# A five-layer graph network on one core: blocks of nodes ranked on chip by tile count, and each pair's GRU cell and next table rows moved into the gather pass

## The chip, the core and the metric

The kernel runs on 1 of the 8 cores of a Trainium2 chip. The metric is the device time in microseconds, the median of three runs. Engines in the profile: PE (TensorE matmul), PEld (TensorE weight load), DVE (VectorE), ACT (ScalarE), POOL (GpSimd), SP (SyncE).

## What is computed

6250 nodes with 128 features `x`, and 100,000 edges sorted by `dst`, of which `src` is uniform and `dst = 6250*u**2` is crowded at low node numbers. Four graph layers are applied with residuals and normalisation. The change concerns layer 0, a gated graph network with 4 steps:

```python
etypes = argmax(edge_feat, axis=1)                 # 4 edge types
h = layernorm_relu(x)
for _ in range(4):
    # message of an edge: row (src, etype) of a table of h @ W_edge[t].T + b_edge[t]
    a = segment_sum(table[src, etype], dst)        # per destination node
    h = gru_cell(a, h)   # r, z = sigmoid(..), n = tanh(..), h' = (1-z)*n + z*h
```

The next table needs the new `h` of every node, and the next step's gathers may read any row of the table. Layer 1 aggregates `edge_attr_128` by `src` (sum, max, count); that work rides inside the four gather passes of layer 0. Layers 2 and 3 are relational convolutions with gather passes of their own (four more).

## The kernel before

Features lie on the 128 partitions and nodes on the free axis, in 49 blocks of 128 nodes, padded to 50 and taken as `STEPS = 25` pairs of `PAIR = 256` columns. In the preparation the edges are put into tiles of 128 so that a tile holds edges of one destination block only; there are `T = 832` tiles. `block_dst` gives the block of each tile.

A gather pass of layer 0 is a loop over `GROUPS_T = 208` steps of `G = 4` tiles, in source turns of 8 steps. POOL issues one indirect DMA for a tile (`gather_pool`, L915), which fetches 128 table rows into one of 16 message slots. ACT copies the indices for two steps at a time (`gather_act`, L928) after PE has used the slots that they will refill. PE multiplies messages by one-hot matrices (`gather_pe`, L938), and DVE adds the sums to the columns of the block (`add_sum`, L970) and makes the next one-hot (`one_hot`, L952). In the same steps `agg_pe`, `agg_act` and `agg_dve` treat a tile of edge attributes in 12 stages; every engine signals each step and waits for the other two engines' step before its next one, so that the engines go in step. After the 208 steps come 12 flush steps without gathers.

After a pass comes the stage `gru(table)`: for each of the 25 pairs PE makes six gate products (L1239 to L1242), ACT two sigmoids (L1262) and a tanh (L1268), DVE five vector operations (L1278 to L1293), and, except after the last pass, PE two table products (L274), DVE two evacuations (L283) and SP one store of 512 KB (L288) into `table4`. The next pass begins when that stage has ended on all engines, since each stage is a `Block`, which they enter and leave together. Sequence: pass, GRU, four times over.

The order of the work is the program's own order on each engine; nothing is scheduled by a planner. `stepped` unrolls a loop and peels its first turns.

Of the kernel before, what the change touches and what calls it, by code (L numbers as in the profile page):

```python
# [23 lines left out]
F32 = mybir.dt.float32  # L24
# [40 lines left out]
SRC_BITS, LO_BITS = 13, 8  # L65
LO_AT, E4_AT, E3_AT, E16_AT = 13, 21, 23, 25
# [27 lines left out]

def cut(i, n):

    return slice(i, i + n) if isinstance(i, int) else bass.ds(i, n)
# [7 lines left out]
def blocks_of(nc, eng, table, i):  # L105
# [3 lines left out]
        skip_runtime_bounds_check_because="it is how many of the BLOCKS blocks begin at or before the tile, less one")  # L109
    return values  # L110


def build(nc, a, out):
# [16 lines left out]
    with ctx:  # L130
# [3 lines left out]
        table4 = nc.dram_tensor("table4", [NP * T4, D], F32, kind="Internal").ap()  # L134
# [18 lines left out]
        block_src = sb("block_src", [1, T], I32)  # L153
        attr_count = sb("attr_count", [P, NB])
# [22 lines left out]
        t_dma = [sem("t_dma0", 16), sem("t_dma1", 16)]  # L177
# [99 lines left out]
        def table_dve(v, i, s, bias, width):  # L277
            v.wait_ge(t_mm.sem, t_mm.at(i + 1))
            if not first(i, 2):
                v.wait_ge(t_dma[s].sem, (i - s) * 8 + t_dma[s].base)  # L280
# [5 lines left out]
        def table_store(eng, i, s, table, width):  # L286
            eng.wait_ge(t_ev.sem, t_ev.at(i + 1))
            eng.dma_start(table.rearrange("(b p r) d -> p b (r d)", p=P, r=width // D)[:, cut(2 * i, 2), :],  # L288
                          bufs["rows"][:, s, :, :]).then_inc(t_dma[s].sem, 16)
# [19 lines left out]
        l0 = ctx.enter_context(ExitStack())  # L309
        gate_w = sb("gate_w", [P, 10, P], F32, l0)  # L310
# [142 lines left out]
        with ExitStack() as ph:  # L453
            addr_src = sb("addr_src", [P, EC], I32, ph)
            lo_src = sb("lo_src", [P, EC], F32, ph)
            with ExitStack() as ph2:
# [23 lines left out]
                small_i = sb("small_i", [P, BLOCKS], I32, ph2)  # L480
                tot = sb("tot", [P, 4], F32, ph2)
# [41 lines left out]
                def first_act(act):  # L523
# [3 lines left out]
                    def x_copy(b, s):  # L527
                        act.wait_ge(s_tp.sem, b + 1)
                        act.activation(xT[:, cut(b * P, P)], ps[:, s, 0:P], ACT.Copy).then_inc(s_tpc.sem, 1)
# [7 lines left out]
                    def stage(i, s):  # L537
# [3 lines left out]
                        if not first(i, 1):  # L541
                            table_store(act, i - 1, 1 - s, table4, T4 * D)
# [3 lines left out]
                    table_store(act, STEPS - 1, (STEPS - 1) % 2, table4, T4 * D)  # L546
# [37 lines left out]
                with nc.Block() as block:  # L584
# [84 lines left out]
                    def _(pe):  # L669
                        pe.wait_ge(s_const.sem, 13)  # L670
                        for o in range(2):
# [8 lines left out]
                            nc.tensor.matmul(ps[0:BLOCKS, 3, 0:1], lhsT=strict[0:BLOCKS, 0:BLOCKS],  # L680
                                             rhs=tot[0:BLOCKS, 0:1], start=True, stop=True).then_inc(s_colp.sem, 1)
                            pe.wait_ge(s_after.sem, o + 1)

# [12 lines left out]
                    def _(v):  # L696
# [14 lines left out]
                        chain(v.memset(place[:], 0.0))  # L711
                        v.wait_ge(s_const.sem, 13)

# [1314 lines left out]
```

## Time and profile before

| | us |
|---|---|
| median of 3 runs (12 us apart at most) | 13495.93 (13482.91 to 13496.51) |
| profiled execution, first to last instruction | 13505.4 |
| POOL busy, DVE busy, PE busy | 8270.1, 7297.3, 8623.3 |
| mean busy of L915, 6656 gathers in 8 passes | 993 ns |

The first 2495 us prepare the edge lists. The four passes and GRU stages of layer 0 take from 2495 to 7531 us, and the other layers the rest. Instructions that only issue, load registers or wait are not counted as busy, so an engine can be taken without being busy: "issue" in a row is idle time that no other engine ended. PEclk is the granted TensorE clock, 1.00 for 2.4 GHz and 0.50 for 1.2 GHz, and a mean of the two in between.

### The profile page before, as it was taken

To read this page: it belongs to the slowest core of one execution; us is meant where nothing else is said; L and a number is where in the kernel's file an instruction comes from. 1 tells how busy PE (TensorE), PEld (TensorE's weight loads), DVE (VectorE), ACT (ScalarE), POOL (GpSimd) and SP (SyncE) were. 2 spreads that over 40 slices of the span, in tenths; PEclk is the share of its full clock that TensorE was granted. 3 is DMA by queue.
4 is the path that set the end of the run, shared out by engine and by line. 5 is a ranking of instruction groups with operands and counts; after the bars stand their busy time and mean duration, and the time that the engine had idled before them with its cause. 6 is when DMAs were issued, how large, how long until landed. Compare 5 with 4: busy or idle time off the path is not lost. (4 is left out here: it accounts for less than half of the span.)

```text
span 13505.4 us, 177321 instructions
## 1 busy us (share of the span) xinstructions
PE 8623.3 (64%) x35222; PEld 6271.1 (46%) x35223; DVE 7297.3 (54%) x25750; ACT 2527.8 (19%) x9343; POOL 8270.1 (61%) x8440
## 2 busy tenths in 40 slices
PE   0200158477877887777877686667966666666666
PEld 0100057366666666665666563224744423432433
DVE  9700665466666666666666425774034454444444
ACT  0100012133333333333333231000100020002000
POOL 1777777777567737773777005774067716773776
PEclk9855555566666676677666789999955555555555
DMA  4100333222322232223223001112012242225222
GB/s 174 23 28 0 88 95 95 65 62 63 62 71 61 62 71 62 63 64 70 64 63 61 4 16 39 50 51 34 20 48 52 52 129 87 52 52 179 52 52 54
DMA packets 507412, 841.41 MB, mean 62 GB/s; under 512 B 198917, under 2 KB 333817, under 8 KB 481370
## 3 DMA queue, kind: packets, MB, share of 16 engines
q0 software_dynamic: 264704, 488.83, 15.9%
q1 hardware_dynamic: 235466, 335.56, 7.5%
q10 hardware_dynamic: 6800, 13.11, 0.3%
q14 instruction: 406, 3.33, 0.1%
q8 instruction: 36, 0.59, 0.0%
HBM read 555.82 MB, written 280.97 MB: 62 GB/s over the span
## 5 line engine op out<-in xcount | busy, mean ns | idle before, releaser
L915 POOL DMA_INDIRECT msg<-table,idx_now x6656 | 6610.5, 993 | 4096.6 <-ACT idx_now L928 2205.5
L938 PE MATMUL ps<-oh,msg 128*128 128x128 f32 (+1 forms) x13312 | 4585.6, 459 | 2808.1 <-DMA msg<-table,idx_now 2270.5
L938 PEld LDWEIGHTS ps<-oh,msg 128*128 128x128 f32 x13312 | 2919.2, 282 | 4417.7 <-DMA msg<-table,idx_now 3378.6
L970 DVE TENSOR_TENSOR big<-ps,big 128x128 f32 (+1 forms) x6656 | 2124.7, 319 | 3046.3 <-PE ps L938 1692.1
L928 ACT ACTIVATE idx_now<-idx 128x8 int32 (+1 forms) x840 | 174.4, 208 | 4942.9 <-PE ps L938 4679.7
L958 DVE TENSOR_SCALAR oh<-iota,node,w 128x128 f32<-128x128 f32 (+1 forms) x3344 | 1041.8, 388 | 55.5 <-issue 55.3
L660 POOL DMA_INDIRECT edge_list<-word_now,addr_now x784 | 809.1, 1032 | 274.5 <-issue 235.3
L849 POOL DMA_INDIRECT attr_rows<-big,addr_now x784 | 793.6, 1012 | 294.2 <-issue 235.3
L952 DVE TENSOR_TENSOR oh<-iota,node 128x512 f32<-128x512 f32 x836 | 575.3, 689 | 449.6 <-issue 222.5
L1082 ACT ACTIVATE sorted<-ps 128x259 f32<-128x259 f32 x832 | 321.8, 387 | 2281.9 <-PE ps L1128 1834.8
L351 PE MATMUL ps<-rel_th,rel_oh 128*128 128x19 bf16 x832 | 57.8, 184 | 1069.0 <-DVE rel_th L392 1055.5
L1118 PE MATMUL ps<-perm,ar 128*128 128x128 f32 x1664 | 572.0, 442 | 3.9 <-DVE attr_count L1191 3.3
L351 PEld LDWEIGHTS ps<-rel_th,rel_oh 128*128 128x128 bf16 x832 | 38.3, 107 | 1089.2 <-DVE rel_th L392 680.4
L1114 PE MATMUL ps<-aoh,ar 128*128 128x128 f32 x1664 | 543.9, 424 | 0.0
L1128 PE MATMUL ps<-back,last 128*128 128x129 f32 x1664 | 475.7, 383 | 0.8 <-DVE big L1184 0.7
L1128 PEld LDWEIGHTS ps<-back,last 128*128 128x128 f32 x1664 | 429.7, 313 | 2.6 <-DVE big L1184 2.4
L1118 PEld LDWEIGHTS ps<-perm,ar 128*128 128x128 f32 x1664 | 397.4, 293 | 5.5 <-DVE attr_count L1191 4.5
L386 ACT ACTIVATE rel_ohT<-ps 128x512 f32<-128x512 bf16 x208 | 124.2, 597 | 1473.1 <-PE ps L372 1470.2
L1114 PEld LDWEIGHTS ps<-aoh,ar 128*128 128x128 f32 x1664 | 397.1, 293 | 0.0
L1115 PEld LDWEIGHTS ps<-ones,aoh 128*128 128x128 f32 x1664 | 396.7, 293 | 0.0
L363 PE MATMUL ps<-rel_inv,rel_ohT 128*128 x1664 | 385.4, 378 | 15.6 <-issue 15.6
L363 PEld LDWEIGHTS ps<-rel_inv,rel_ohT 128*128 128x128 f32 x1664 | 378.0, 332 | 29.0 <-issue 28.9
(272 smaller groups left out, 13438.5 us busy)
## 6 DMA issues: line engine op xcount, KB each, us to landing
msg<-table,idx_now POOLq DMA_INDIRECT x6656, 2.5
table<-z_rows SPq DMA_DIRECT2D x100, 1024.0 KB, 3.9
attr_rows<-big SPq DMA_DIRECT2D x52, 1032.0 KB, 26.0
ar<-attr_rows SPq DMA_DIRECT2D x832, 64.5 KB
big<-in_edge_attr SPq DMA_DIRECT2D x48, 1024.0 KB
table<-table_rows SPq DMA_DIRECT2D x75, 512.0 KB, 2.8
table<-big ACTq DMA_DIRECT2D x25, 512.0 KB, 3.5
edge_list<-word_now,addr_now POOLq DMA_INDIRECT x784
```

Of the source, the lines that this page charges most:

```text
L363: last = nc.tensor.matmul(rel_out(4 + s % 2)[:, k, :], lhsT=bufs["rel_ohT"][:, s % 2, k, :], rhs=rel[:, ds(blocks[k] * RT, RT)], start=Tru ...
L660: g.indirect_dma_start(edge_list, bass.IndirectOffsetOnAxis(ap=addr_now[0:parts, s, j:j + 1], axis=0), word_now[0:parts, s, j:j + 1], None ...
L849: g.indirect_dma_start(attr_rows, bass.IndirectOffsetOnAxis(ap=addr_now[0:parts, s, j:j + 1], axis=0), rows_now[0:parts, s, j, :], None).t ...
L915: g.indirect_dma_start(bufs["msg"][:, s, :], None, table, bass.IndirectOffsetOnAxis(ap=bufs["idx_now"][:, h, s % HALF:s % HALF + 1], axis=0))\
L938: last = nc.tensor.matmul(sum_of(q, k, width), lhsT=bufs["msg"][:, q * G + k, :], rhs=bufs["oh"][:, (q % 2) * G + k, :], start=True, stop= ...
L952: v.tensor_tensor(bufs["oh"][:, (q % 2) * G:(q % 2 + 1) * G, :], iota[:, 0:width].unsqueeze(1).to_broadcast([P, G, width]), code[:, cut(g ...
L958: last = v.tensor_scalar(bufs["oh"][:, (q % 2) * G + k, :], iota[:, 0:width], code[:, cut(g * G + k, 1)], weight[:, cut(g * G + k, 1)], AL ...
L970: v.tensor_tensor(at, sum_of(q, k, width), at, ALU.add).then_inc(g_add.sem, 1)
L1114: mm(dve_bank[:, SUM:SUM + P], lhsT=ar[:, at(3, 8), 0:D], rhs=one, start=True, stop=True)
L1115: last = mm(dve_bank[:, CNT:CNT + 1], lhsT=one, rhs=ones[:, 0:1], start=True, stop=True)
L1118: mm(act_bank[:, FEAT:FEAT + P], lhsT=ar[:, at(6, 8), 0:D], rhs=bufs["perm"][:, at(6, 4), :], start=True, stop=True)
L1128: last = mm(dve_bank[:, PICK:PICK + P + 1], lhsT=bufs["last"][:, at(11, 4), :], rhs=bufs["back"][:, at(11, 2), :], start=True, stop=True)
```

## The change

1. The preparation ranks the 49 destination blocks by tile count, fewest first, with the last (partial) block kept last (`below`, `pos_of`, `block_at`). Columns on chip are now in rank order; the tables in DRAM and the output keep the node order. Every store of a block's rows therefore loads its place into a register (`places_of`, a TENSOR_LOAD) and is one DMA for a block, not one for a pair.
2. The stage `gru` is gone. Its work on pair `j` is done within turn `j + LEAD` (`LEAD = 3`, a turn has 8 steps) of the pass, in pieces at fixed steps of the turn: PE gates at steps 1 and 2, ACT at 2, 4 and 6, DVE at 3 and 5, table products at 6 and 7, evacuations at 7 and at 0 of the next turn, stores by SP at step 2 of the next. Pairs 23 and 24 come in the flush, which grows from 12 to 16 steps and one more for the last evacuation.
3. New table rows go into the other of two tables, since the pass still reads the first.
4. `sumT` is cleared pair by pair after its GRU, by DVE, in place of a whole memset at the start of passes 2 to 4. `walked` peels 5 turns in place of 2. Buffers are single in place of double.

The core of the diff (the waits for `table=False` are left out here):

```diff
+        def gru_pe(pe, u, s, turn, table):
+            j = turn - LEAD
+            if s == 1:
+                pe.wait_ge(g_add.sem, g_add.at(done * G))
+                ...
+                for k in range(2):
+                    o = ps[:, 6, k * PAIR:(k + 1) * PAIR]
+                    nc.tensor.matmul(o, lhsT=gate_w[:, k, :], rhs=a_, start=True, stop=False)
+                    last = nc.tensor.matmul(o, lhsT=gate_w[:, 3 + k, :], rhs=h_, start=False, stop=True)
+                last.then_inc(r_mm.sem, 1)
+            if s == 2:
+                ...
+                nc.tensor.matmul(ps[:, 7, 0:PAIR], lhsT=gate_w[:, 2, :], rhs=a_, start=True, stop=True)
+                nc.tensor.matmul(ps[:, 7, PAIR:2 * PAIR], lhsT=gate_w[:, 5, :], rhs=h_, start=True, stop=True)\
+                    .then_inc(r_nm.sem, 1)
+            if table and s in (6, 7):
+                if s == 6:
+                    pe.wait_ge(h_ready.sem, h_ready.at(j + 1))
+                nc.tensor.matmul(ps[:, s, :], lhsT=bufs["h_now"][:, (s - 6) * P:(s - 5) * P], rhs=edge_w,
+                                 start=True, stop=True).then_inc(f_mm.sem, 1)
...
+        def gru_dve(v, s, turn, table):
+            ...
+            if s == 5:
+                v.wait_ge(r_n.sem, r_n.at(j + 1))
+                v.tensor_tensor(t1, hT[:, col(j)], nn, ALU.subtract).then_inc(r_d.sem, 1)
+                ...
+                v.tensor_tensor(bufs["h_now"][:], nn, t2, ALU.add).then_inc(h_ready.sem, 1)
+                v.tensor_scalar(sumT[:, col(j)], iota[:, 0:PAIR], 0.0, None, ALU.mult)
+            if table and s == 7:
+                rows_out(j, 0)
+
+        def gru_sp(sp, j, table):
+            sp.wait_ge(f_ev.sem, f_ev.at(j * 2 + 2))
+            to = table.rearrange("(b p r) d -> p b (r d)", p=P, r=T4)
+            blocks = places_of(nc, sp, block_at, j * 2, 2)
+            for k in range(2):
+                sp.dma_start(to[:, ds(blocks[k], 1), :].rearrange("p o f -> p (o f)"), bufs["rows"][:, k, :])\
+                    .then_inc(f_dma.sem, 16)
...
                     def _(pe):
-                        def step(u, s):
+                        def step(u, s, turn):
                             if known(u, 0):
                                 gather_pe(pe, u, s % TURN)
                             agg_pe(pe, u, s)
-
-                        stepped(pe, AU, 8, step, peel=2)
-                        for s in range(FLUSH):
-                            step(AU + s, s)
+                            gru_pe(pe, u, s, turn, more)
+
+                        walked(pe, AU, FLUSH, step, LEAD + 2)
...
-            gru(part < 3)
+            gru_over(more)
```

On PE, within the loop of a pass, at the border of two steps. The names: `ps<-ident,scan` to `ps<-back,last` end the attribute work of a step, `ps<-oh,msg` are the next step's four gather products. Before:

```order
L1124 MATMUL ps<-node,permb 128x1
L1126 MATMUL ps<-ident,scan 128x128
L1128 MATMUL ps<-back,last 128x129
L932 REGISTER_ALU
L934 REGISTER_ALU
L938 MATMUL ps<-oh,msg 128x128 x4
```

Now, after step 1 of a turn:

```order
L1192 MATMUL ps<-node,permb 128x1
L1194 MATMUL ps<-ident,scan 128x128
L1196 MATMUL ps<-back,last 128x129
L1314 ISA
L1319 ISA
L1319 MATMUL ps<-big,gate_w 128x256
L1320 REGISTER_ALU
L1320 MATMUL ps<-hT,gate_w 128x256
L1319 MATMUL ps<-big,gate_w 128x256
L1320 MATMUL ps<-hT,gate_w 128x256
L1000 REGISTER_ALU
L1002 REGISTER_ALU
```

Four gate products stand between a step's attribute work and the next gather products; two more stand so after step 2, and one table product each after steps 6 and 7.

On DVE, after step 5 of a turn, between the attribute work (`attr_count`) and the next step's one-hot (`oh<-iota,node`):

```order
L1259 TENSOR_TENSOR attr_count<-ps,attr_count 128x1
L1380 ISA
L1380 TENSOR_TENSOR t<-hT,nn 128x256
L1382 TENSOR_TENSOR t<-rz,t 128x256
L1387 REGISTER_ALU
L1388 TENSOR_TENSOR h_now<-nn,t 128x256
L1389 REGISTER_ALU
L1389 TENSOR_SCALAR big<-iota 128x256
L1020 ISA
L1020 TENSOR_TENSOR oh<-iota,node 128x512
```

These three vector operations and the clearing of the pair's sums (`big<-iota`) came from the GRU stage and from the start of the next pass; before, L952 followed `attr_count` with nothing between.

## Rows read from the trace of the kernel before

**Rows 1.** Windows over layer 0: window, length, busy (instructions) by engine, PEclk, DMA share, GB/s

```profile
2495.40:3610.80 1115.40, 854.48 (x4440) 738.50 (x4441) 751.82 (x3423) 400.69 (x1719) 851.92 (x832) 0.65 0.26 62
3610.80:3646.00 35.20, 27.45 (x141) 22.91 (x140) 23.73 (x117) 13.26 (x50) 0.00 (x0) 0.60 0.29 16
3646.00:3773.00 127.00, 115.41 (x399) 74.48 (x397) 84.49 (x175) 41.74 (x101) 0.00 (x0) 0.99 0.26 99
3777.30:4884.80 1107.50, 881.50 (x4437) 755.40 (x4437) 740.23 (x3417) 400.63 (x1719) 854.18 (x832) 0.63 0.26 61
4884.80:5057.00 172.20, 147.34 (x541) 100.60 (x540) 109.25 (x301) 53.93 (x150) 0.00 (x0) 0.87 0.28 81
5057.00:6150.90 1093.90, 837.38 (x4438) 726.77 (x4439) 738.73 (x3421) 400.12 (x1719) 840.63 (x832) 0.66 0.27 63
6150.90:6321.30 170.40, 145.11 (x539) 99.39 (x539) 108.36 (x296) 53.92 (x150) 0.07 (x2) 0.88 0.27 81
7414.80:7531.50 116.70, 100.31 (x439) 80.69 (x439) 77.25 (x245) 53.86 (x149) 0.04 (x1) 0.84 0.10 6
```

**Rows 2.** Waits in a pass, 3000 to 3500 us: who waited for whom, total, times, longest

```profile
PEld ps L938 <- DMA msg<-table,idx_now: 135.2, 172, 2.8
POOL msg L915 <- issue: 107.0, 351, 0.3
...
DVE oh L952 <- issue: 36.2, 12, 3.3
```

**Rows 3.** Timeline of ACT, one copy of gather indices: start, length, idle before

```profile
3091.14 0.21 ACT L928 ACTIVATE idx_now<-idx 128x8 int32 x1 [2.47 <-PE ps L938]
```

**Rows 4.** Timeline of POOL, gathers 440 and 448 of the first pass

```profile
3088.99 0.98 POOL L915 DMA_INDIRECT msg<-table,idx_now  x1 [0.30 <-issue]
...
3099.33 0.94 POOL L915 DMA_INDIRECT msg<-table,idx_now  x1 [0.30 <-issue]
```

**Rows 5.** Groups of the GRU stages: shapes, count | busy us, mean ns | idle before

```profile
L274 PE MATMUL ps<-gate_w,h_now 128*128 128x512 f32 x300 | 150.4, 624 | 33.9 <-DVE h_now L1293 33.2
L1239 PE MATMUL ps<-big,gate_w 128*128 (+1 forms) x400 | 125.5, 396 | 7.4 <-PEq L1317 4.5 <-DVE t L1281 1.6
L283 DVE TENSOR_TENSOR table_rows<-ps,edge_bias 128x512 f32<-128x512 f32 x150 | 96.6, 686 | 49.9 <-PE ps L274 49.9
L1262 ACT ACTIVATE rz<-ps,b_rz 128x256 f32<-128x256 f32 x200 | 83.4, 467 | 204.0 <-PE ps L1242 179.7 <-DVE h_now L1293 24.3
L1241 PE MATMUL ps<-big,gate_w 128*128 (+1 forms) x200 | 60.4, 384 | 0.0
L1268 ACT ACTIVATE nn<-t,b_ih 128x256 f32<-128x256 f32 x100 | 50.8, 508 | 63.2 <-DVE t L1281 63.2
L1278 DVE SCALAR_TENSOR_TENSOR t<-ps,b_hh,rz 128x256 f32<-128x256 f32 x100 | 48.3, 483 | 75.6 <-ACT rz L1262 75.6
L1285 DVE TENSOR_TENSOR t<-hT,nn 128x256 f32<-128x256 f32 x100 | 41.8, 418 | 18.5 <-ACT nn L1268 18.5
L1262 ACT ACT_TABLE_LOAD x1 | 1.3, 1283 | 2.3 <-PEq L1317 2.3
```

**Rows 6.** Windows: 20 us and 5 us of the first pass, at either clock

```profile
3020.60:3040.80 20.20, 18.32 (x85) 16.18 (x86) 14.72 (x70) 6.34 (x28) 15.77 (x15) 0.51 0.24 59
3042.50:3047.60 5.10, 3.00 (x22) 2.41 (x22) 4.52 (x22) 1.88 (x8) 4.17 (x4) 1.00 0.25 64
```

**Rows 7.** Timelines of DVE and POOL, one one-hot and the gather beside it

```profile
3024.70 0.68 DVE L952 TENSOR_TENSOR oh<-iota,node 128x512 f32<-128x512 f32 x1
3024.75 1.46 POOL L915 DMA_INDIRECT msg<-table,idx_now  x1 [0.30 <-issue]
```

**Rows 8.** Windows of later layers: a pass without attribute work, the second stage of `table_16`

```profile
9840.00:10885.00 1045.00, 645.26 (x1646) 411.87 (x1646) 461.47 (x1649) 21.25 (x102) 791.62 (x832) 0.50 0.22 52
12226.30:12405.70 179.40, 117.79 (x468) 41.51 (x468) 79.70 (x145) 76.31 (x178) 0.04 (x1) 0.64 0.77 295
```

**Rows 9.** Groups of DVE, 1000 to 2495 us: the first instruction after the preparation

```profile
L875 DVE MEMSET node<- 128x4 f32 x1 | 0.1, 62 | 665.6 <-DMA words<-edge_list 665.6
```

More of the change, by code:

```diff
@@ L92, in stepped, with walked @@
         step(i, i % unroll)
+def walked(eng, total, flush, step, peel):
+    for u in range(peel * TURNS):
+        step(u, u % TURNS, u // TURNS)
+    with eng.Fori(0, total // TURNS - peel) as q:
+        for s in range(TURNS):
+            step(q * TURNS + (peel * TURNS + s), s, q + peel)
+    for u in range(total, total + flush):
+        step(u, u % TURNS, u // TURNS)
 def cut(i, n):
@@ L109, in blocks_of, with places_of @@
         skip_runtime_bounds_check_because="it is how many of the BLOCKS blocks begin at or before the tile, less one")
+    return values
+def places_of(nc, eng, table, i, n, most=NB - 1):
+    _, values = nc.values_load_multi_w_load_instructions(
+        table[0:1, cut(i, n)], [eng.engine], min_val=0, max_val=most,
+        skip_runtime_bounds_check_because="it is a permutation of the blocks, whose last ones keep their places")
     return values
@@ new lines, in gru_act @@
+        def gru_act(act, s, turn):
+            j = turn - LEAD
+            if not live(j):
+                return
+            if s == 2:
+                act.wait_ge(r_mm.sem, r_mm.at(j + 1))
+                if not first(j, 1):
+                    act.wait_ge(h_ready.sem, h_ready.at(j))
+                for k in range(2):
+                    last = act.activation(bufs["rz"][:, k, :], ps[:, 6, k * PAIR:(k + 1) * PAIR], ACT.Sigmoid,
+                                          bias=b_rz[:, k:k + 1])
+                last.then_inc(r_rz.sem, 1)
+            if s == 4:
+                act.wait_ge(r_t2.sem, r_t2.at(j + 1))
+                act.activation(bufs["nn"][:], bufs["t2"][:], ACT.Tanh, bias=b_ih[:, 2:3]).then_inc(r_n.sem, 1)
+            if s == 6:
+                act.wait_ge(h_ready.sem, h_ready.at(j + 1))
+                act.activation(hT[:, col(j)], bufs["h_now"][:], ACT.Copy).then_inc(r_cp.sem, 1)
@@ L1314, in build @@
             with ExitStack() as own:
+                more = part < 3
                 gather_bufs(own)
                 agg_bufs(own)
+                gru_bufs(own)
                 with nc.Block() as block:
@@ L1319, in _ @@
                     def _(sp):
-                        stepped(sp, AU, 8, lambda u, s: agg_sp(sp, part, u, s))
+                        to = table4[(part + 1) % 2]
+                        def step(u, s, turn):
+                            agg_sp(sp, part, u, s)
+                            if more and s == 2:
+                                gru_sp(sp, turn - (LEAD + 1), to)
+                        walked(sp, AU, 0, step, LEAD + 2)
+                        if more:
+                            for j in range(AU // TURNS - LEAD - 1, STEPS):
+                                gru_sp(sp, j, to)
+                            sp.wait_ge(f_dma.sem, f_dma.at(STEPS))
                     @block.gpsimd
                     def _(g):
-                        gather_pool(g, table4)
+                        gather_pool(g, table4[part % 2])
                     @block.scalar
```

252 lines of the change are left out of this document (138 added, 114 removed).

## The prediction, made before the changed kernel was run

> **What bounds the kernel now.** I read the windows by stage first, then the waits inside a pass, then the timelines of POOL and ACT, then the groups of the GRU stage. A pass of layer 0 has POOL issuing 832 gathers in 1093.9 to 1115.4 us [rows 1]. POOL is busy 840 to 854 us of that, and each gather has 0.30 us before it that waits for nothing (107.0 us over 351) [rows 2]: 832 x 0.30 = 250 us, and 250 + 852 fills the pass. So POOL's issue is the bound, one gather in about 1.33 us, a step of four in 5.33 us, a turn of eight steps in 42.7 us. PE waits for messages (135.2 us in 500) [rows 2], and is idle 23% of the pass. Then POOL stands still for 166.5 us (3610.8 to 3777.3), 172.2 and 170.4 us, and 116.7 us pass after the last gather until layer 1 begins [rows 1]: 626 us in all, 35 us of each being the flush with its change of stage and the rest the 25 GRU pairs.
>
> How much may the engines lag before POOL feels it? ACT copied the indices for gather 448 at 3091.14 [rows 3], and POOL reached that gather at 3099.33, 8.0 us after the copy was done, although the half turn of POOL had begun only at 3088.99 [rows 4]. So a lag of up to 8 us in PE or ACT costs POOL nothing, as long as it is made up. The existing hiccup, 3 us once in a turn where DVE stands at the loop's head (12 times in 500 us) [rows 2], disappears in that.
>
> **What goes.** The three gaps and the tail, 509.1 + 116.7 = 625.8 us, shrink to a longer flush. From the last gather to the GRU's start it is 35.2 us, about 3.3 us of them leaving and entering a block (my reading of the break between them): 32. In the flush the pieces of pair 23 fall among steps that still have attribute work; I take +4 us. Pair 24 begins one step later than the attribute work ends and is a bare chain, with durations of the stage [rows 5]: PE gates of step 1, (125.5 + its twin's 122.8)/100 = 2.5 us; two sigmoids 0.84; t1 and t2 0.91; tanh 0.51; three operations 1.27; two table products 150.4/75 = 2.0; two evacuations 1.3; with some 2 us of handing over between engines 11.5 us. Then 4.3 us from the last evacuation to the next pass's first gather, as now (3773.0 to 3777.3) [rows 1]; the store's landing lies in it. A backlog of PE at the pass's end, 5 us. Together 57 us in place of 170: 509.1 - 3 x 57 = 338 us gained. The tail has no table: 32 + 4 + 8.2 + 1 + 4 = 49 in place of 116.7: 68 us. Sum of what goes: 406 us. The bounds of the new gap: 48 us if pair 23 hides and there is no backlog; 75 us if every flush step goes at the low clock.
>
> **What comes into the pass.** PE gets, in each of 25 turns, gates 1.255 + 1.228 + 0.604 + 0.600 us and table products 2.0 us, 5.7 us in all, measured at a clock of 0.99 [rows 1, 5]; at half the clock twice that, 11.4. At the low clock a step of PE takes 18.32/20.2 x 5.33 = 4.8 us, at the full clock 3.00/5.1 x 5.33 = 3.1 us [rows 6]. A turn with GRU therefore needs 8 x 4.8 + 11.4 = 50 us of PE at the low clock and 30.5 at the full one, against POOL's 42.7. It fits if the full clock is there for 37% of the time; now it is 30% (0.65 = 0.5 + 0.5 x 0.30) [rows 1]. PE's full clock came, in the rows, where PE had no holes: 0.99 in the GRU stage with PE 91% busy. When PE lags behind the gathers, its holes (the waits for messages) go, so I expect the clock to be granted more often, and take 0.70 to 0.80. Within a turn the lag peaks after step 2: at the low clock 5.0 + 2.4 less twice 0.5 of slack, 6.4 us, inside the 8. I put stalls of POOL at 0.1 us a turn, 10 us over 4 passes; the bounds are 0 and the rival below.
>
> DVE gets 0.9 us in step 3, 1.27 and the clearing (about 0.3) in step 5, and two evacuations of 0.69: 4 us in a turn of 42.7, of which it is busy 28.9 now (740/1107.5 x 42.7) [rows 1, 5]. It has room. ACT gets 1.9 us and is busy 36%. The exchange of tables for sigmoid and tanh was made once in the whole layer (1 load against 200 sigmoids) [rows 5], although copies lie between: no loads come in.
>
> DVE has a second hold on POOL. The gather that began 0.05 us into a one-hot took 1.46 us in place of 0.94 [rows 7]: it was held until the one-hot's end. The one-hot of the later passes (a scalar operation with one tensor) costs nothing of that: 791.62/832 = 0.951 us a gather against 854.18/832 = 1.027 here [rows 1, 8], 0.076 x 32 = 2.4 us a turn. I put that down to the operations with two tensors from SBUF: one-hot 0.69, scan 0.42 and difference 0.29, eight times, 11.2 us in a turn. The GRU brings three of them (L1285 and its two followers), 1.27 us: 2.4 x 1.27/11.2 = 0.27 us a turn, over 100 turns 27 us. Bounds: 0 if they fall between POOL's writes, 1.27 x 100 = 127 us if each is paid in full.
>
> This is where the Trainium skill (SBUF — State Buffer, section "Who interferes with whom") bears on it: it says that an instruction with two SBUF inputs contends with GpSimd, and that copies and scalar operations that run in a two-port mode do too. By the first half the trace agrees. By the second the clearing of the sums would be a fourth such operation, and the sum would be 6 us longer; the passes with scalar one-hots at 0.951 us [rows 8] speak against it, so I leave it out.
>
> **Smaller edits.** The ranking adds some dozen tiny operations to DVE before the first scatter, on the path: +3 us (bounds 0 and 8). The copy of x through a register, and the first table's stores by ACT, lie beside POOL's scatters, behind which DVE then waits 665.6 us [rows 9]: nothing, and it would take more than that to show. The memsets of `sumT` (5.4 us by the windows' memset of that shape, my reading of the timeline) go from three passes, but POOL started beside them: nothing. SP's register load before each store of `table_16` and of the output stands in a loop that waits for the stores to land; the stage has its DMA engines 77% busy [rows 8]. For 100 + 25 stores at 0.04 us net: +5 us; bounds 0 and 125 x 0.25 = 31. The stores of 512 KB a turn in the pass raise the DMA share from 0.26 by about 0.03, and messages may land later, which the 8 us cover.
>
> **The sum.** 13505.4 - 406 + 10 + 27 + 3 + 5 = 13144 us on the profile's span. The median of the runs lies 9.5 us below that span, so 13135 us.
>
> **The rivals.** (a) The clock does not rise above today's share. For it: it is 0.50 through the whole later pass with PE 62% busy [rows 8], and in 20 us of this pass with PE 91% busy [rows 6]. Then PE needs 8 x (0.7 x 4.8 + 0.3 x 3.1) + 0.7 x 11.4 + 0.3 x 5.7 = 34.3 + 9.7 = 44.0 us a turn, 1.3 over POOL's; over 100 turns +130, less 10 of stalls counted: 13255. (b) The flush is slow: low clock, instructions fetched in line for 17 steps, the chain of pair 24 at half speed. 90 us a gap, 80 for the tail: +33 x 3 + 31 = +130: 13265. (c) Slower than before: PE is left at the low clock for good once the gates stand between its steps. PE then sets the pass with 50 us a turn, 7.3 over, 730 us in all, 13135 + 720 = 13855. It decides from an excess of 3.6 us a turn on (365/100), that is, if the full clock is there less than 14% of a pass. Against it are 0.99 in the GRU stage and 0.63 to 0.66 in every pass [rows 1]. For TensorE's clock the Trainium skill (TensorE: Matmul & The Clock Gate, section "What's actually happening") says that the gate follows how busy PE has been; by that (c) can't last, for a PE that is the bound has no holes. The trace's GRU stages agree. (d) The change doesn't do what it says: some wait in the new chain, whose buffers are single, keeps the pieces of a pair from meeting their steps, and ACT, which waits in order, copies the indices late by more than 8 us. Each piece is waited for a step or more after it was made, so it would need a lag of a whole step; half a step a turn, 2.6 us, would give +260: 13395.
>
> **How the numbers follow.** Forecast 0.68 (own range 13080 to 13210), (a) 0.13, (b) 0.08, (c) 0.03, (d) 0.05, and 0.03 for a gain above 430 us, with gaps of 48 us and no price in the pass (13060). The range 13060 to 13300 holds the forecast's whole spread, (a) and (b). 0.2% is 27 us, about what runs of this kernel can tell from no change. Faster by more than that is all but (c) and the outer part of (d): 0.95; within 0.02; slower 0.03.
>
> **What would show it.** In the changed profile: POOL's mean per gather 1.03 to 1.04 us in the four passes, and gathers from 2498 us on with gaps of about 57 us; PEclk in a pass above 0.70; no waits of POOL for the index copy beyond a few us a pass; passes of 1100 to 1115 us. It is wrong if a pass is longer than 1150 us, with PE over 90% busy (a, c) or with ACT or DVE waiting for gate products (d); or if a gap is over 75 us (b).

## The result, and the profile of the changed kernel

The changed kernel takes 13102.24 us (median of 4 runs, 13093.61 to 13109.05) against 13496.22 us (4 runs, 13482.91 to 13500.68): a ratio of 0.971, with an interval of 0.9696 to 0.9724, or 394 us. The prediction was 13135 us with a range of 13060 to 13300. The profiled execution spans 13097.7 us against 13505.4.

The windows over the same stretches as in [rows 1] and [rows 8] (window, length, busy time and instructions of PE, PEld, DVE, ACT and POOL, PEclk, DMA share, GB/s):

```profile
2498.90:3595.20 1096.30, 849.95 (x4801) 715.45 (x4801) 823.79 (x3602) 437.05 (x1811) 832.84 (x832) 0.76 0.28 72
3595.20:3645.20 50.00, 35.62 (x175) 26.13 (x175) 34.09 (x147) 16.28 (x60) 0.01 (x1) 0.77 0.32 45
3645.20:4737.60 1092.40, 861.92 (x4802) 724.85 (x4802) 805.31 (x3595) 435.96 (x1809) 839.15 (x832) 0.75 0.28 74
...
5925.90:7017.40 1091.50, 849.06 (x4711) 728.68 (x4711) 782.38 (x3547) 435.24 (x1809) 838.22 (x832) 0.73 0.25 62
...
10419.20:10736.90 317.70, 186.14 (x568) 74.16 (x567) 157.50 (x248) 94.91 (x228) 0.00 (x0) 0.51 0.44 169
11783.80:11986.00 202.20, 124.32 (x468) 41.59 (x468) 79.62 (x145) 76.48 (x178) 0.00 (x0) 0.56 0.67 262
13031.50:13097.70 66.20, 41.06 (x118) 21.97 (x117) 27.82 (x70) 9.81 (x26) 0.00 (x0) 0.60 0.33 56
```

A pass now holds some 360 PE instructions more than in [rows 1] and is shorter, 1096.3 and 1092.4 us against 1115.4 and 1107.5; the clock granted to PE in it rose from 0.65 and 0.63 to 0.76 and 0.75. The gap of 166.5 us is 50.0. The second stage of `table_16` is 202.2 us long against 179.4 in [rows 8], with its DMA share down from 0.77 to 0.67. Here is the whole span, by the same boundaries in both traces (from a pass's first gather to the end of its last):

| stretch | before | after | difference | forecast |
|---|---|---|---|---|
| start to first gather | 2495.4 | 2498.9 | +3.5 | +3 |
| four passes of layer 0 | 4410.4 | 4371.2 | -39.2 | +37 |
| three gaps between them | 509.1 | 147.3 | -361.8 | -338 |
| tail and start of layer 1 | 784.4 | 713.6 | -70.8 | -68 |
| the two stages of `table_16` | 474.5 | 520.0 | +45.5 | +4 |
| after the last gather | 54.1 | 66.2 | +12.1 | +1 |
| layers 1 and later, the rest | 4777.5 | 4780.5 | +3.0 | 0 |

The last column sums to -361 and the measured one to -408. The waits between 3000 and 3500 us in the changed kernel (who waited for whom: total, times, longest), which answer to [rows 2]:

```profile
PEld ps L1006 <- DMA msg<-table,idx_now: 128.2, 151, 2.1
POOL msg L983 <- issue: 108.8, 357, 0.3
...
POOL msg L983 <- ACT idx_now L996: 7.6, 25, 0.3
```

POOL still issues without a pause: 0.30 us before each gather, and the wait for the index copy is never longer than that, so it is the same 0.3 us under another name. The groups between 2498 and 7062 us (shapes, count, busy us, mean ns, idle before), three of the GRU's pieces inside the pass:

```profile
L1319 PE MATMUL ps<-big,gate_w 128*128 (+1 forms) x400 | 168.8, 515 | 0.0
L1347 ACT ACT_TABLE_LOAD x1 | 1.3, 1283 | 0.0
L1380 DVE TENSOR_TENSOR t<-hT,nn 128x256 f32<-128x256 f32 x100 | 41.1, 411 | 2.3 <-ACT nn L1352 2.3
```

The gate product costs 515 ns in the pass, at a granted clock of 0.73 to 0.76, against 396 in the stage of its own [rows 5], at 0.84 to 0.99; one load of ACT's table serves all four passes, as assumed.

**Inside a gap.** The timeline of the first gap (start, length, engine, line, what, idle before) shows pair 24's chain, after its first 3 us almost alone on the engines:

```profile
3630.19 0.60 PE L1319 MATMUL ps<-big,gate_w 128*128 128x256 f32 x2
3632.12 0.84 ACT L1347 ACTIVATE rz<-ps,b_rz 128x256 f32<-128x256 f32 x2 [1.61 <-PE ps L1320]
3634.25 0.51 ACT L1352 ACTIVATE nn<-t,b_ih 128x256 f32<-128x256 f32 x1 [1.30 <-DVE t L1377]
3639.70 0.69 DVE L1363 TENSOR_TENSOR table_rows<-ps,edge_bias 128x512 f32<-128x512 f32 x1 [1.01 <-PE ps L1334]
3645.19 1.33 POOL L983 DMA_INDIRECT msg<-table,idx_now  x1 [50.03 <-ACT idx_now L996]
```

From the last gather's end (3595.2) to the first gate product 35.0 us; the chain 3630.19 to 3640.39, 10.2 us; from there to the next gather 4.8 us.

**What holds a gather.** POOL's mean gather (its busy time over 832) fell from 1.024, 1.027, 1.010 and 1.010 us in the four passes to 1.001, 1.009, 1.007 and 1.007. To see why, I took every gather, with what it lasted beyond 0.944 us and which DVE instruction ran 0.25 us after its start, and summed by that instruction. The collision itself looks as in [rows 7]. The changed kernel's timelines of DVE and POOL:

```profile
3893.07 0.68 DVE L1020 TENSOR_TENSOR oh<-iota,node 128x512 f32<-128x512 f32 x1
3893.12 1.45 POOL L983 DMA_INDIRECT msg<-table,idx_now  x1 [0.30 <-issue]
```

The gather's excess of 0.51 us ends with the one-hot (3893.75), if it is counted from 0.12 us after the gather's start.

| over the four passes, us (gathers met) | before | after |
|---|---|---|
| beside a one-hot | 199 (545) | 136 (465) |
| beside the scan | 29 | 36 |
| all that gathers last beyond 0.944 us | 248 | 208 |

The passes are shorter by those 40 us, and by nothing else. A gather held by a one-hot can also be told by its end: its excess ends 0.127 us before the one-hot's recorded end if it is counted from the gather's own start (the last section has the rows). Counted so, one-hots held 141, 152, 120 and 122 gathers in the four passes before, 535 in all, and 108, 109, 113 and 128 now, 458 in all, for a mean of 0.38 us before and 0.31 now. If one-hots and gathers met by chance alone, the four passes would lose about 86 us to one-hots (my estimate: 832 one-hots, each with 0.52 us in which it can hold a gather, for half of that on the mean, and a gather every 1.31 us). Both kernels lie above that, the changed one by less. That the GRU's pieces, coming at several steps of a turn, shift DVE's steps against POOL's is my reading of it, not shown by itself. The GRU's own operations cost little: counted by the end, L1380 held 42 gathers for 6.7 us in the four passes, L1382 15 for 2.4, and the clearing of the sums (L1389) 19 for 1.1.

**The stores.** The timeline of ACT in the second half of `table_16`'s loop (one entry for each block's evacuation), in the first stage of the kernel before:

```profile
11099.88 1.08 ACT L1862 ACTIVATE z_rows<-ps 128x512 f32<-128x512 f32 x2 [1.20 <-DMA table<-z_rows]
11102.84 1.09 ACT L1862 ACTIVATE z_rows<-ps 128x512 f32<-128x512 f32 x2 [1.69 <-DMA table<-z_rows]
11105.30 1.09 ACT L1862 ACTIVATE z_rows<-ps 128x512 f32<-128x512 f32 x2 [1.17 <-DMA table<-z_rows]
```

and in the second stage of the changed kernel:

```profile
11899.73 1.09 ACT L1976 ACTIVATE z_rows<-ps 128x512 f32<-128x512 f32 x2 [1.82 <-DMA table<-z_rows]
11902.90 1.09 ACT L1976 ACTIVATE z_rows<-ps 128x512 f32<-128x512 f32 x2 [1.88 <-DMA table<-z_rows]
11906.01 1.08 ACT L1976 ACTIVATE z_rows<-ps 128x512 f32<-128x512 f32 x2 [1.84 <-DMA table<-z_rows]
```

Two blocks take 5.42 us before and 6.28 after. Over the second half of either stage a block takes 2.73 us before and 3.15 after, 0.42 us more; for 50 stores 21 us, against 22.6 and 22.8 measured for the two stages. The evacuation waits for the landing of the store two blocks earlier, and that store now begins with a register load. In this loop each block had a store of its own before too, so the load is all that is new. After the last gather, the chain of the changed kernel (first its shares by line, then start, length and piece):

```profile
by line: SPq L2121 25.2%; SPq L130 17.7%; issue 14.3%; DMA out_dram<-o_nat 5.0%; SPq L91 1.9%; PE ps L2075 1.8%; ACT o_nat L2104 1.7%; PE ps L2069 1.0%; DVE o_fin L2093 0.7%; DVE o_st L2089 0.6%; SPq L2115 0.5%; ACTq L2103 0.0%
...
13063.72 0.48 SPq L130
13064.36 0.33 SPq L2121
13064.88 0.33 SPq L2121
13065.71 0.48 SPq L130
```

SP's own queue sets the pace: a load of the places (L130) 0.48 us, two stores (L2121) at 0.33 each, and with what lies between 1.99 and 1.69 us a pair in turn, 1.84 on the mean. Before, PE and DVE set it.

### The profile page after: what moved, and what is told of

Read it like the earlier page. It is cut to its first block and busy times, and to the rows that moved or that the text cites. A ratio compares the mean times of both kernels' runs of the same rounds, so it can differ in the third digit from the quotient of the medians.

```text
span 13097.7 us, 176633 instructions
## 1 busy us (share of the span) xinstructions
PE 8251.2 (63%) x35232; PEld 5933.1 (45%) x35233; DVE 7276.9 (56%) x25858; ACT 2519.7 (19%) x9344; POOL 8233.6 (63%) x8440
## 5 line engine op out<-in xcount | busy, mean ns | idle before, releaser
L1006 PE MATMUL ps<-oh,msg 128*128 128x128 f32 (+1 forms) x13312 | 4342.7, 437 | 2769.4 <-DMA msg<-table,idx_now 2323.7
L1006 PEld LDWEIGHTS ps<-oh,msg 128*128 128x128 f32 x13312 | 2748.8, 263 | 4427.2 <-DMA msg<-table,idx_now 3380.1
L1038 DVE TENSOR_TENSOR big<-ps,big 128x128 f32 (+1 forms) x6656 | 2116.7, 318 | 2824.4 <-PE ps L1006 1698.1
L1186 PE MATMUL ps<-perm,ar 128*128 128x128 f32 x1664 | 506.8, 397 | 7.4 <-DVE big L1252 4.9
L1182 PE MATMUL ps<-aoh,ar 128*128 128x128 f32 x1664 | 478.3, 379 | 0.0
L1196 PE MATMUL ps<-back,last 128*128 128x129 f32 x1664 | 422.9, 346 | 0.0
L307 DVE COPY table_rows<-ps 128x128 f32<-128x128 f32 (+1 forms) x100 | 37.7, 419 | 654.8 <-PE ps L1797 494.4
L1196 PEld LDWEIGHTS ps<-back,last 128*128 128x128 f32 x1664 | 378.2, 277 | 2.4 <-issue 2.1
L1186 PEld LDWEIGHTS ps<-perm,ar 128*128 128x128 f32 x1664 | 344.8, 256 | 9.1 <-DVE big L1252 5.7
```

What stands on the lines that cost most here:

```text
L1006: last = nc.tensor.matmul(sum_of(q, k, width), lhsT=bufs["msg"][:, q * G + k, :], rhs=bufs["oh"][:, (q % 2) * G + k, :], start=True, stop= ...
L1038: v.tensor_tensor(at, sum_of(q, k, width), at, ALU.add).then_inc(g_add.sem, 1)
L1182: mm(dve_bank[:, SUM:SUM + P], lhsT=ar[:, at(3, 8), 0:D], rhs=one, start=True, stop=True)
L1186: mm(act_bank[:, FEAT:FEAT + P], lhsT=ar[:, at(6, 8), 0:D], rhs=bufs["perm"][:, at(6, 4), :], start=True, stop=True)
L1196: last = mm(dve_bank[:, PICK:PICK + P + 1], lhsT=bufs["last"][:, at(11, 4), :], rhs=bufs["back"][:, at(11, 2), :], start=True, stop=True)
```

## The experiments

Six of the eight kernels are edits of the changed kernel, experiment 5 is that kernel itself, and experiment 3 is the kernel before with one part of the change. The first four ran on one chip, where the kernel before took 13520.4 us (median of 7), the last four on another, with 13510.3 us (7).

**1. SP's register loads ahead of the waits.**

```diff
         def table_store(eng, i, s, table, width):
-            eng.wait_ge(t_ev.sem, t_ev.at(i + 1))
             to = table.rearrange("(b p r) d -> p b (r d)", p=P, r=width // D)
             blocks = places_of(nc, eng, block_at, i * 2, 2)
+            eng.wait_ge(t_ev.sem, t_ev.at(i + 1))
```

and so in the stores of `table_16` and of the output.

> The changed kernel, with SP's register loads of block places issued ahead of the semaphore waits of the stores (table_16, output, tables of layer 2) in place of behind them; the stores are the same. Theory A: the changed kernel's two table_16 stages (317.7 and 202.3 us against 295.1 and 179.4) and its end after the last gather (66.2 against 54.1) are longer because each store waits for a register load first, in loops that wait for the store to land: the stages return to about 295 and 180, the end to about 57, and the whole is 50 us faster than the changed kernel, about 13050. Rival: the stores themselves are slower because their places are scattered and each goes by a register address: the stages stay at 317 and 202, the time at 13100.

13071.5 us (13066.5 to 13085.04), 0.9671 [0.9655, 0.9687]; the changed kernel on the other chip has 0.9703 (experiment 5), so the edit brings 0.0032 x 13520 = 43 us. Windows over the two stages of `table_16` and the end:

```profile
10433.20:10728.60 295.40, 178.25 (x567) 72.34 (x566) 157.60 (x248) 94.83 (x228) 0.00 (x1) 0.55 0.48 182
11773.60:11952.10 178.50, 115.10 (x468) 39.20 (x467) 79.70 (x145) 76.30 (x178) 0.00 (x0) 0.63 0.76 296
12998.60:13064.70 66.10, 37.93 (x118) 20.26 (x117) 27.75 (x70) 9.79 (x26) 0.00 (x0) 0.68 0.33 56
```

Both stages are back at the time of before (295.1 and 179.4 us), DMA share too. So their 45 us were the register load on the way from the evacuation to the store's landing, and not the stores' scattered places; the load costs nothing in time in which SP waits anyway. The end keeps its 66 us: there SP has no such time, and the order of load and wait is all the same to it.

**2. One-hots as four scalar operations.**

```diff
-                v.tensor_tensor(bufs["oh"][:, (q % 2) * G:(q % 2 + 1) * G, :], ...
+                for k in range(G):
+                    last = v.tensor_scalar(bufs["oh"][:, (q % 2) * G + k, :], iota[:, 0:width],
+                                           code[:, cut(g * G + k, 1)], None, ALU.is_equal)
+                last.then_inc(g_oh.sem, 1)
```

> The changed kernel, with the one-hot of layer 0's passes made by four scalar comparisons (one SBUF input each, as in the later passes) in place of one comparison of two tensors. Theory B: what lengthens gathers from 0.944 to 1.00 us is DVE's operations with two SBUF inputs, the one-hot for two thirds of it (30 to 35 us of about 50 in a pass, by overlap in the trace): the mean gather goes to about 0.965 us, each pass to about 1056 us, and the whole is 130 to 150 us faster, about 12960. Rival: DVE, 75% busy in a pass, gets 0.4 us more a step and with PE's lag makes POOL wait: no gain, or a loss of up to 50 us.

13059.69 us (13040.85 to 13068.34), 0.9661 [0.9645, 0.9677], by the same reckoning 57 us of gain, less than half of the 130 to 150 expected. Windows over the first two passes, and the waits between 4000 and 4500 us, in the second:

```profile
2496.60:3568.70 1072.10, 836.39 (x4800) 704.94 (x4801) 863.90 (x4217) 437.29 (x1811) 808.60 (x832) 0.77 0.30 74
3619.70:4716.70 1097.00, 771.45 (x4810) 675.52 (x4811) 849.71 (x4219) 430.94 (x1810) 812.38 (x832) 0.77 0.30 73
```

```profile
PE ps L1006 <- DVE big L1038: 166.1, 60, 8.8
...
DVE oh L1021 <- issue: 55.6, 12, 5.4
...
POOL msg L983 <- ACT idx_now L996: 28.2, 23, 2.9
```

The first pass gains 28 us against experiment 5's repetition of the changed kernel, at a mean gather of 0.972 us. In the second pass POOL's busy time is nearly as low, but it stands still 18 times in 26 turns, for 36.8 us in all: PE waits for DVE, DVE for nothing that the profile shows (once a turn, 4.6 us on the mean and 5.4 at most), and POOL in the end for the index copy, up to 2.9 us. The swap gives DVE three instructions more a step; I take it that the slack of 8 us that [rows 3, 4] showed is used up here. So the hold by the two-tensor one-hot is real, but it is not all of the gather's excess: beside the scan 11 to 19 us a pass remain, beside the GRU's two operations 4 to 5, and beside the new scalar one-hots 5 to 7.

**3. The ranking alone**, with the GRU in a stage of its own as before (the stage's functions and the pass's block loop taken from the kernel before, `FLUSH = 12`).

> One part alone: the ranking of blocks with its register loads and split stores, but the GRU as a stage after each pass as in the kernel before. Theory C: the ranking costs (3 us in the preparation, 45 us in table_16, 12 at the end, and about 0.4 us a store in the three GRU stages where it can be hidden by DVE's work) and gives nothing: about 13560 us; its passes are 1094 to 1115 us long as before. Rival: the shorter first two passes of the changed kernel (1096 and 1092 against 1115 and 1108) come from the ranked order of the tiles: then its passes are 1091 to 1096 us long and the time about 13520.

13577.44 us (13555.57 to 13582.25), 1.0043 [1.0026, 1.006]. Windows over the second pass, its gap, and the first stage of `table_16`:

```profile
3763.60:4870.80 1107.20, 883.47 (x4440) 757.95 (x4441) 741.55 (x3421) 400.79 (x1719) 853.88 (x832) 0.63 0.26 61
4870.80:5041.80 171.00, 143.66 (x538) 98.00 (x536) 108.45 (x296) 53.91 (x150) 0.03 (x1) 0.89 0.26 80
10882.00:11197.00 315.00, 183.70 (x567) 75.83 (x566) 157.81 (x248) 94.71 (x228) 0.02 (x1) 0.52 0.45 170
```

The ranking by itself costs 57 us by the medians, and 51 of them show in the profile: +19.9 and +19.5 us in the two stages of `table_16`, +11.8 at the end. It brings nothing by itself: gaps and clock are those of before, and the passes (1100.8, 1107.2, 1105.1 and 1089.0, 4402 us in all) nearly so. The first pass, though, is as short here as in the changed kernel (1096.3), and the third is 11 us longer than before, so a single pass proves little. One-hots held 562 gathers in the four passes, for 199 us against 202 before (counted by the end) and 144 in the changed kernel. The profiled execution was the fastest of the four, 22 us below their median, and where the others spent these 22 us isn't known.

**4. More work for PE in each turn**: the sigmoid gates' products made twice, the table products three times.

```diff
-                for k in range(2):
+                for k in (0, 1, 0, 1):
...
+                for _ in range(3):
+                    last = nc.tensor.matmul(ps[:, s, :], lhsT=bufs["h_now"][:, (s - 6) * P:(s - 5) * P], rhs=edge_w,
+                                            start=True, stop=True)
```

> The changed kernel with more PE work in each turn: the sigmoid gates are computed twice and each table product three times, with the same result, 6.5 us more a turn at the full clock. Theory D: the clock is granted as PE's holes go, and POOL stays the bound: PEclk in a pass rises from 0.75 to 0.85 to 0.95, passes stay within 15 us of 1092, the whole is at most 60 us slower. Rival (prediction's rival a): the share of the full clock stays, PE needs 50 us a turn and sets the pass: 100 turns x 7 = 700 us slower.

13150.56 us (13138.23 to 13161.19), 0.9729 [0.9712, 0.9745]. Windows over the second pass and the gap behind it:

```profile
3655.50:4748.80 1093.30, 907.34 (x5161) 742.80 (x5161) 804.96 (x3591) 434.86 (x1809) 839.90 (x832) 0.81 0.30 73
4748.80:4809.20 60.40, 46.82 (x217) 32.25 (x215) 35.45 (x152) 16.39 (x60) 0.04 (x1) 0.84 0.27 38
```

The passes are as long as without it (4363 us in all), though PE is busy 907 us instead of 862: the granted clock rose again, to 0.80 and 0.81 in the first three passes. (The fourth, without table products, has 0.73 here as in the changed kernel.) Nearly the whole price, 35 us by the ratios, is paid in the gaps, 11 us each against experiment 5. In the second pass, then, 0.63 without the GRU's pieces, 0.75 with them, 0.81 with these too: the clock gives back most of what the added work costs. Rival (c), a PE left at the low clock for good once it has more to do, goes the other way from all three.

**5. The changed kernel again**, unaltered, as the yardstick of the second chip.

> The changed kernel once more, unaltered, on the chip of the three beside it. Theory C: the 39 us by which its four passes were shorter than before's are partly chance of where DVE's operations fall against POOL's gathers: its four passes lie between 1088 and 1102 us with a sum of 4360 to 4395, so that about 10 us of the 39 come and go; the stages of table_16 (317, 202) and the gaps (50, 48, 49) repeat within 2 us. Rival: all four passes repeat within 2 us, and the gain is the change's own.

13109.76 us (13101.43 to 13116.21), 0.9703 [0.9687, 0.9719]. Passes of 1100.7, 1091.0, 1093.2 and 1094.2 us, 4379 in all against 4371; experiment 1, whose edit doesn't touch the passes, has 4385. So the sum of the passes varies by 14 us from one execution to the next, while gaps and `table_16` repeat within 2.5. The one-hots beside gathers cost 32.1 and 33.6 us in the first two passes, against 28.8 and 34.3 in the first profile and 49.7 and 60.4 before. Where the 39 us lie shows better pass by pass. The first three passes together take 3280, 3285 and 3286 us in these three traces, 3272 in experiment 4, and 3317 before and 3313 in experiment 3, where the GRU isn't in them: 27 to 37 us. The fourth, which has the gate products but no table products, gained nothing that shows (1091.5, 1094.2 and 1098.6 against 1093.6 and 1089.0). The gain is thus seen in three traces against two, and its size is known to some 10 us.

**6. Six more two-tensor operations a turn on DVE.**

```diff
+                for k in range(3):
+                    v.tensor_tensor(bufs["spare"][:, k, :], hT[:, col(j)], iota[:, 0:PAIR], ALU.subtract)
```

ahead of the GRU's operations at step 3 and at step 5.

> The changed kernel with six more DVE operations with two SBUF inputs a turn (128x256, 0.42 us, results unused), three in step 3 and three in step 5. Theory B: such an operation costs POOL by where it falls against the start of a gather; by the ratio of the prediction (2.4 us for 11.2) 2.5 us more of them cost 0.54 us a turn, 54 us in all; by what the GRU's own three cost in the changed kernel (1.2 to 2.6 us a pass for 1.27 us a turn) 10 to 20 us. Rival, every such microsecond is paid: 250 us. Rival, none of it is (the hold comes from something else): 0.

13265.77 us (13262.14 to 13277.65), 0.9819 [0.9802, 0.9835]: 156 us more than experiment 5. The passes take 4519.6 us, 141 more. The timelines of DVE and POOL at step 5 of a turn:

```profile
4018.78 1.08 DVE L1384 TENSOR_TENSOR spare<-hT,iota 128x256 f32<-128x256 f32 x3
4018.82 2.20 POOL L983 DMA_INDIRECT msg<-table,idx_now  x1 [0.30 <-issue]
4019.78 0.41 DVE L1385 TENSOR_TENSOR t<-hT,nn 128x256 f32<-128x256 f32 x1
4020.23 0.43 DVE L1387 TENSOR_TENSOR t<-rz,t 128x256 f32<-128x256 f32 x1
```

One gather stood behind four operations: 2.20 us less 0.94 is 1.26, and 4018.82 + 0.12 + 1.26 = 4020.20, where the fourth (L1385) ends. Each of the two runs of three met a gather in 23 of 25 turns of the second pass, for 26.6 and 19.5 us, 1.0 us a run; the pass grew by 44. None of the numbers on record was right: 0.56 us paid for each us of such work lies between the ratio's share of the prediction (0.21) and full price. An operation alone may fall between two gathers' starts; a run as long as the distance of two gathers (1.1 to 1.4 of 1.3 us) hardly can, and then it is paid nearly from where the gather meets it to its end.

**7. The first two together.**

> Both edits that gained: register loads ahead of the waits, and scalar one-hots in layer 0. The gains lie in different stages and add: 45 + 66, 110 us under the changed kernel on the same chip; POOL waits for the index copy at step 4 of some turns as in the run with scalar one-hots alone, since DVE then sets the pass (0 to 40 us a pass, by chance).

13005.7 us (12999.76 to 13008.26), 0.9623 [0.9607, 0.9639]: 104 us under experiment 5. Passes of 1073.2, 1096.2, 1077.0 and 1073.6 us, stages of `table_16` 292.9 and 180.0. The gains add up, and the stalls of the second pass are there again (18, 35.4 us).

**8. A mix**: the one-hots for steps 4, 5 and 6 of a turn, made at steps 3 to 5 beside the GRU's work, stay as they were, the other five are scalar; register loads ahead of waits; the output's places loaded once for two pairs, each block of a pair stored by another queue (SP and ACT).

```diff
+            if weight is None and q % 8 not in (4, 5, 6):
+                for k in range(G):
+                    last = v.tensor_scalar(...)
...
-                            blocks = places_of(nc, sp, block_at, i * 2, 2, FULL - 1)
-                            for k in range(2):
-                                sp.dma_start(to[:, ds(blocks[k], 1), :]..., nat[:, s, k, :])
+                            if s == 0:
+                                held[0] = places_of(nc, sp, block_at, i * 2, 4, FULL - 1)
+                            sp.wait_ge(o_cp.sem, i + 1)
+                            sp.dma_start(to[:, ds(held[0][2 * s], 1), :]..., nat[:, s, 0, :])
```

> A version meant to beat all: register loads ahead of the waits, scalar one-hots except at steps 3, 4 and 5 of a turn, where DVE has the GRU's work, and the output's two stores a pair issued by SP and ACT, with one register load for two pairs. Theory: the stalls of POOL at step 4 go (passes 1065 to 1075), and the end after the last gather, in which SP sets the pace with 0.48 + 2 x 0.33 us and more a pair, falls from 66 to 55 us: 130 to 150 us under the changed kernel. Rival: three tensor one-hots in eight are held against POOL as before, and the passes are 1080.

12990.13 us (12986.67 to 12998.09), 0.9612 [0.9596, 0.9628]: 120 us under experiment 5, the fastest of all, if short of the 130 to 150 expected. Windows over the second pass and the end, and the chain of the end by line:

```profile
3639.40:4709.70 1070.30, 846.72 (x4801) 726.21 (x4801) 832.38 (x3982) 433.61 (x1809) 817.05 (x832) 0.73 0.31 75
12939.80:12996.30 56.50, 31.93 (x118) 18.64 (x118) 27.24 (x70) 9.81 (x26) 0.01 (x1) 0.77 0.38 65
```

```profile
by line: DMA out_dram<-o_nat 38.8%; ACT o_nat L2116 8.9%; ACTq L130 8.2%; issue 4.4%; PE ps L2084 2.1%; SPq L2135 1.4%; PE ps L2078 1.2%; DVE o_fin L2102 0.9%; DVE o_st L2098 0.8%; ACTq L2112 0.0%
```

No stall of POOL is left in the second pass, but gathers are held again beside the one-hots that stayed (13.7 us there). The passes, 1089.5, 1070.3, 1078.1 and 1081.0, sum to what experiment 7 has (4319 against 4320): what the stalls cost there, holds cost here. What the profiles show of the gain over experiment 7 (7 us between the spans, 16 between the medians) is the end, 56.5 us instead of 66.2, where the chain now goes mostly by the landing of stores, and no longer by SP.

## Why the prediction came out right, step by step

**The bound.** It said POOL's issue bounds the pass and would go on doing so. It does: 0.30 us before each gather with nothing to wait for, no stall of POOL beyond one at the very start of the first pass (10.5 us, in the kernel before and in experiment 3 too). The 10 us put down for stalls were none. Rival (d) is out by the same rows.

**The clock.** It took 0.70 to 0.80 in the pass. The profile has 0.73 to 0.76, and experiment 4, made to raise the load again, 0.81. The reason it gave was that PE's waits for messages go when it lags; they hardly did in the 500 us compared, 128.2 us against 135.2 [rows 2]. So the size is shown, and the reason stays open. Rivals (a) and (c) fall here.

**The gaps.** Of 57 us, the chain of pair 24 was sized well (11.5 against 10.2) and so were the 4.3 us behind it (4.8). Up to pair 24's first gate product it had 41 us, 32 for the flush, 4 for pair 23 and 5 for a backlog; it is 35.0, about what it was before the change (35.2). The gap is 49 us on the average of three, the 24 us of gain above the forecast. Rival (b), 90 us, is out.

**The passes.** This is the term with the wrong sign. Forecast: +27 us for the GRU's three operations by the rate of the others, and +10, with passes of 1100 to 1115 us and a mean gather of 1.03 to 1.04; measured: -39, passes of 1091 to 1096 us and a mean gather of 1.001 to 1.009. The price of the three operations themselves was too high: 9 us in the four passes, 11 in experiments 1 and 5, 18 in experiment 2, and 27 in the forecast. What the step left out is that the eight one-hots of a turn move too, and meet gathers less often and for less: -63 us by the table, +7 at the scan. That it is the GRU in the pass that does it rests on experiment 3 against the traces of experiments 1, 4 and 5; by which way stays open. And the rate of 0.21 us per us was no constant to carry further, as experiment 6 showed with 0.56. The last section's rows say why: a hold ends with the operation, so its price by chance grows faster than the operation's length. By them the GRU's three operations would cost about 7 us in the four passes (my estimate, 0.25 us each in which a gather can be held, for half of that on the mean), and not 27. The step also had the clearing of the sums at nothing, for the later passes' 0.951 us; it held 19 gathers for 1.1 us, so nearly nothing, but not because it is free.

**The stores with a register load.** Forecast +5 with bounds 0 and 31; measured +58, beyond the upper bound. The step put 0.04 us on a store, reasoning that the loop waits for landings anyway. But such a loop is the place where each instruction between the evacuation and the store counts in full: 0.42 us a block, 50 blocks, twice. The bound was wrong in its price, 0.25 us for a register load that takes 0.48 (125 of those are 60 us), and the end was taken for one more waiting loop where it was SP's issue that became the bound. Experiment 1 showed the first, experiments 1 and 8 the second.

**The sum.** The last two errors cancel nearly (76 us too high in the passes, 53 too low in the stores), the gaps and tail were worth 27 us more than said, and so the span falls by 46 us more than said. By the medians it is 33, since the median now lies 4.5 us above the profiled span, where before it lay 9.5 below. That the number came so near is in part luck, this cancelling. Two slips in the working touch neither sum nor chances: DVE's busy time in a turn is 28.5 us where it says 28.9, and the full clock's share under which rival (c) would decide is 18 to 19% by its own figures, not 14%.

## What to carry to other kernels

Work that waits in a stage of its own can go into a pass that another engine bounds, if its pieces stay within the lag that the bounding engine doesn't feel; read that lag off two timelines first. In a loop that waits for stores to land, everything between the data's readiness and the store is on the path, a register load as well: put it ahead of the wait. And a price read as a rate over many operations (how long DVE holds POOL's gathers) doesn't carry over to operations of another length: short ones cost less by the us, runs as long as the distance of two gathers are paid nearly in full, and moving anything shifts how often all the others collide. One execution's pass is no measure of that: repeat it.

## What the runs showed of the hardware

**Which DVE operations hold a gather.** The starts and ends in the first four passes of all ten traces give one reading. Take a gather that begins at least 0.045 us after the recorded start of a DVE operation whose tensors all lie in SBUF, and more than 0.15 us before its recorded end. It lasts beyond 0.944 us until 0.127 us before that recorded end. So it was, within 0.015 us, for all 2788 such gathers at the one-hots with two tensors, 810 at the difference `fall`, 130 at the GRU's L1380, 109 at L1382 and 223 at the clearing of the sums. None that began less than 0.02 us after the operation was held by it. Two gathers of the second pass of the kernel before, at `fall`:

```profile
4479.10 0.29 DVE L1160 TENSOR_TENSOR fall<-sorted 128x128 f32<-128x128 f32 x1
4479.15 1.06 POOL L915 DMA_INDIRECT msg<-table,idx_now  x1 [0.31 <-issue]
...
4300.25 0.36 DVE L1160 TENSOR_TENSOR fall<-sorted 128x128 f32<-128x128 f32 x1
4300.28 0.94 POOL L915 DMA_INDIRECT msg<-table,idx_now  x1 [0.30 <-issue]
```

The first was held for 0.12 us. The second began 0.03 us after `fall`, went free, and `fall` lasted 0.36 us instead of 0.29. So it was in all ten traces: beside the 324 gathers that began 0 to 0.04 us after it, `fall` took 0.32 to 0.36 us. In these rows whichever came first held the other up. An operation of 0.28 us thus leaves little time to be met in and holds a gather for 0.12 us at most, one of 0.69 us for 0.52. The operations `perm` and scan, which overlap, hold as one, up to 0.37 us. Operations with an operand in PSUM hold none: at the accumulation (L1038) 3213 gathers began that would have been held by the same rule, and lost 0.018 us at most. Neither do memsets (84 gathers) nor the one-column `cols` (142), and why `cols` goes free stays open.

The scalar operations were not harmless, as the prediction had it. `last` and `aoh` (128x128, one at a time) held gathers for 0.057 and 0.036 us on the mean, 360 of 407 and 306 of 397 of them by the rule above. In the first pass of layer 1 a gather began during four scalar one-hots and took 0.18 us longer than 0.94 (changed kernel, timelines of DVE and POOL):

```profile
8102.86 1.64 DVE L1026 TENSOR_SCALAR oh<-iota,node,w 128x384 f32<-128x384 f32 x4
8103.10 1.12 POOL L983 DMA_INDIRECT msg<-table,idx_now  x1 [0.30 <-issue]
```

There 219 of 278 gathers beside these one-hots (128x384) were held, by up to 0.31 us and 41 us in the pass; in experiment 2, with 128x128, by up to 0.15. The prediction set aside the rule of the Trainium skill (SBUF — State Buffer, section "Who interferes with whom") that scalar operations in a two-port mode contend as well; these gathers show that scalar operations can hold POOL, and whether the ones here ran in such a mode no run shows. The Trainium skill states its rule on two SBUF inputs, in the same section, for GpSimd instructions that read SBUF, which the prediction left out; the gathers here take their indices from `idx_now` in SBUF, and the 810 of 810 at `fall` bear the rule out.

**SP's queue.** A load of block places into registers took 0.48 us of SP and a store addressed by it 0.33 us, 1.84 us on the mean for a pair with its load; the load was free wherever SP would have waited (experiment 1).

**The clock.** The second pass had 0.63, 0.75 and 0.81 of the full clock granted with 4437, 4802 and 5161 matrix instructions, and PE was busy 881.50, 861.92 and 907.34 us: with the first 365 more it was even less busy.
